# A message-passing kernel: where its visit codes are kept, and how many visits a loop body has

## The diff under test

The codes are no longer stored to DRAM. VectorE writes them into an SBUF table `vtab`, in which the codes of loop body number n, with four before and four after them, are one row of 16 on partition n modulo 128. Each engine loads its codes from that row, at a partition that is known only at run time. All bodies now have 8 visits; the loops with 16 are gone.

```diff
-U = 2 * Q
+ROW_Q = 2 * Q
+PAGE = P * Q
+PAGES = (G * (N // W + 1) + Q + PAGE - 1) // PAGE
...
-        vis = nc.dram_tensor("vis", (VMAX,), I32).ap()
+        vtab = sb("vtab", [P, PAGES * ROW_Q], I32)
...
-        def codes(eng, kind, first, n):
+        def codes(eng, kind, body, first, n):
+            c = first + LAG_ADD
+            if isinstance(body, int):
+                row = vtab[body:body + 1, c:c + n]
+            else:
+                page = nc.s_assert_within(body >> (P.bit_length() - 1), 0, PAGES - 1, ...)
+                at = nc.s_assert_within(body & (P - 1), 0, P - 1, ...)
+                row = bass.at_runtime_partition(vtab[0:1, bass.ds(page * ROW_Q + c, n)], at)
             _, got = nc.values_load_multi_w_load_instructions(
-                vis[bass.ds(first, n)].rearrange("(a b) -> a b", a=1), engines=[kind], min_val=0,
+                row, engines=[kind], min_val=0,
...
-                with act.Fori(1, n_lead) as i:
-                    visits(Q, base + i * Q, codes(act, ENG.Activation, i * Q + 1, Q))
-                with act.Fori(0, n_long) as i:
-                    first = act.snap(n_lead * Q + i * U)
-                    visits(U, base + first, codes(act, ENG.Activation, first + 1, U))
+                with act.Fori(1, n_bodies - 1) as i:
+                    visits(Q, base + i * Q, codes(act, ENG.Activation, i, 1, Q))
...
-                with pe.Fori(0, n_long) as i:
-                    first = pe.snap(n_lead * Q + i * U)
-                    visits(U, base + first, codes(pe, ENG.PE, first - LAG_SUM, U))
+                with pe.Fori(1, n_bodies - 1) as i:
+                    visits(Q, base + i * Q, codes(pe, ENG.PE, i, -LAG_SUM, Q))
...
-            with dve.Fori(0, n_blocks) as b:
...
-                stand(dve, s_vis, b * 16 + 16)
+            with dve.Fori(0, n_pages) as b:
+                for q in range(0, ROW_Q, J):
...
+                    dve.tensor_tensor(vtab[:, bass.ds(b * ROW_Q + q, J)], vsum, num, ALU.add)
...
-                with dve.Fori(0, n_long) as i:
-                    first = dve.snap(n_lead * Q + i * U)
-                    visits(U, base + first, codes(dve, ENG.DVE, first - LAG_ADD, U + LAG_ADD + 1), l)
+                with dve.Fori(1, n_bodies - 1) as i:
+                    visits(Q, base + i * Q, codes(dve, ENG.DVE, i, -LAG_ADD, Q + LAG_ADD + 1), l)
...
-            with dve.Fori(1, n_short) as i:
-                code = codes(dve, ENG.DVE, i * Q - LAG, Q + LAG)
+            with dve.Fori(1, n_bodies) as i:
+                code = codes(dve, ENG.DVE, i, -LAG, Q + LAG)
```

More of the change, by code:

```diff
@@ L65 @@
 FLOOR = 1e15
-VB = 512
-VMAX = G * (N // W + 1) + 2 * VB
-assert RING * ITS == G and LAG_ADD <= Q and PARTS * TP == NT and T0 * RW <= 512 and PAD_DST < NP and NWX >= NW
+ROW_Q = 2 * Q
+PAGE = P * Q
+PAGES = (G * (N // W + 1) + Q + PAGE - 1) // PAGE
+VMAX = PAGES * PAGE
+assert RING * ITS == G and LAG_ADD + Q + 1 <= ROW_Q and PARTS * TP == NT and T0 * RW <= 512 and PAD_DST < NP and NWX >= NW
 def build(nc, x, src, dst, et, Ws, Wd, att_s, att_d, gat_b, Wr, rel_b, gate_w, gate_b, loop_w, out):
@@ L127, in build @@
         rstd = sb("rstd", [P, NT])
-        vcode = sb("vcode", [P, J], I32)
-        vnum = sb("vnum", [P, J])
+        vtab = sb("vtab", [P, PAGES * ROW_Q], I32)
+        vnum = sb("vnum", [P, ROW_Q])
         ctl_f = sb("ctl_f", [1, 1])
-        ctl = sb("ctl", [1, 6], I32)
+        ctl = sb("ctl", [1, 4], I32)
         incl_i = sb("incl_i", [1, G], I32)
@@ L177, in build @@
         s_ctl = sem("s_ctl")
-        s_code = sem("s_code")
-        s_vis = sem("s_vis")
         s_ready = sem("s_ready")
@@ L239, in counts @@
             eng.wait_ge(s_ctl, 1)
[L240 to L244, removed]
             return (eng.value_load(ctl[0:1, 0:1], min_val=G // Q, max_val=VMAX // Q),
-                    eng.value_load(ctl[0:1, 4:5], min_val=2, max_val=3),
-                    eng.value_load(ctl[0:1, 5:6], min_val=(G // Q - 4) // 2, max_val=VMAX // U - 4))
-        def codes(eng, kind, first, n):
+                    eng.value_load(ctl[0:1, 1:2], min_val=G, max_val=VMAX),
+                    eng.value_load(ctl[0:1, 3:4], min_val=G - Q, max_val=VMAX - Q))
+        def codes(eng, kind, body, first, n):
+            c = first + LAG_ADD
+            assert 0 <= c and c + n <= ROW_Q
+            if isinstance(body, int):
+                row = vtab[body:body + 1, c:c + n]
+            else:
+                page = nc.s_assert_within(body >> (P.bit_length() - 1), 0, PAGES - 1, skip_runtime_bounds_check_because=MADE)
+                at = nc.s_assert_within(body & (P - 1), 0, P - 1, skip_runtime_bounds_check_because=MADE)
+                row = bass.at_runtime_partition(vtab[0:1, bass.ds(page * ROW_Q + c, n)], at)
             _, got = nc.values_load_multi_w_load_instructions(
-                vis[bass.ds(first, n)].rearrange("(a b) -> a b", a=1), engines=[kind], min_val=0,
+                row, engines=[kind], min_val=0,
                 max_val=(RING << 15) - 1, skip_runtime_bounds_check_because="made on chip from slot, group and window")
@@ L286, in _ @@
                              a[(GR + full_rows) * GE:E].rearrange("(p e) -> p e", p=1)).then_inc(s_edge, 16)
[L288 to L293, removed]
+            _, n_visits, _ = counts(sp)
             sp.sem_inc(s_free, RING)
@@ L348, in _ @@
                       allow_small_or_imprecise_dtypes=True).then_inc(s_const, 1)
-            pool.iota(vnum[:], [[1, J]], base=0, channel_multiplier=J,
+            pool.iota(vnum[:], [[1, ROW_Q]], base=-LAG_ADD, channel_multiplier=Q,
                       allow_small_or_imprecise_dtypes=True).then_inc(s_const, 1)
@@ L402, in _ @@
             act.dma_start(loop_sb[:], loop_w).then_inc(s_w, 16)
-            n_visits, tail = counts(act)
-            _, n_lead, n_long = bodies(act)
+            n_bodies, n_visits, tail = counts(act)
             for s, n in ((s_p, LAG), (s_pc, LAG_SUM)):
@@ L458, in _ @@
                 base = l * n_visits
-                code = codes(act, ENG.Activation, 0, Q + 1)
+                code = codes(act, ENG.Activation, 0, 0, Q + 1)
                 relu(base + 1, 0, code[0])
                 visits(Q, base, code[1:], back=False)
-                with act.Fori(1, n_lead) as i:
-                    visits(Q, base + i * Q, codes(act, ENG.Activation, i * Q + 1, Q))
-                with act.Fori(0, n_long) as i:
-                    first = act.snap(n_lead * Q + i * U)
-                    visits(U, base + first, codes(act, ENG.Activation, first + 1, U))
-                visits(Q, base + tail, codes(act, ENG.Activation, tail + 1, Q - 1), more=False)
+                with act.Fori(1, n_bodies - 1) as i:
+                    visits(Q, base + i * Q, codes(act, ENG.Activation, i, 1, Q))
+                visits(Q, base + tail, codes(act, ENG.Activation, n_bodies - 1, 1, Q - 1), more=False)
                 for b in range(LAG):
@@ L539, in _ @@
                     last.then_inc(s_set, 1)
-            n_visits, tail = counts(pe)
-            n_short, n_lead, n_long = bodies(pe)
+            n_bodies, n_visits, tail = counts(pe)
             pe.sem_inc(s_pt, LAG + 1)
@@ L596, in _ @@
                 base = l * n_visits
-                visits(Q, base, codes(pe, ENG.PE, 0, Q - LAG_SUM), back=False)
-                with pe.Fori(1, n_lead) as i:
-                    visits(Q, base + i * Q, codes(pe, ENG.PE, i * Q - LAG_SUM, Q))
-                with pe.Fori(0, n_long) as i:
-                    first = pe.snap(n_lead * Q + i * U)
-                    visits(U, base + first, codes(pe, ENG.PE, first - LAG_SUM, U))
-                code = codes(pe, ENG.PE, tail - LAG_SUM, Q + LAG_SUM)
+                visits(Q, base, codes(pe, ENG.PE, 0, 0, Q - LAG_SUM), back=False)
+                with pe.Fori(1, n_bodies - 1) as i:
+                    visits(Q, base + i * Q, codes(pe, ENG.PE, i, -LAG_SUM, Q))
+                code = codes(pe, ENG.PE, n_bodies - 1, -LAG_SUM, Q + LAG_SUM)
                 visits(Q, base + tail, code[0:Q])
@@ L664, in _ @@
             pe.wait_ge(s_mu, NT)
-            with pe.Fori(0, n_short) as i:
-                code = codes(pe, ENG.PE, i * Q, Q)
+            with pe.Fori(0, n_bodies) as i:
+                code = codes(pe, ENG.PE, i, 0, Q)
                 for k in range(Q):
@@ L771, in _ @@
             dve.tensor_single_scalar(ctl[:, 1:2], ctl[:, 0:1], Q, ALU.mult)
-            dve.tensor_single_scalar(ctl[:, 5:6], ctl[:, 0:1], -3, ALU.add)
+            dve.tensor_single_scalar(ctl[:, 2:3], ctl[:, 0:1], P - 1, ALU.add)
             dve.drain()
[L775 to L783, removed]
-            dve.tensor_copy(incl_i[:, G - 1:G], ctl[:, 1:2])
[L785 to L791, removed]
+            dve.tensor_copy(incl_i[:, G - 1:G], ctl[:, 1:2])
+            dve.tensor_single_scalar(ctl[:, 3:4], ctl[:, 1:2], -Q, ALU.add)
+            dve.tensor_single_scalar(ctl[:, 2:3], ctl[:, 2:3], P.bit_length() - 1,
```

(36 more changed lines are left out.)

## The computation

```python
for i in range(3):                                   # 4 heads of 32
    xs, xd = h @ Ws[i], h @ Wd[i]
    e  = leaky_relu(sum(xs*a_s)[src] + sum(xd*a_d)[dst], 0.2)
    ex = exp(e - segment_max(e, dst)[dst])
    h  = segment_sum(xs[src] * ex / (segment_sum(ex, dst)[dst] + 1e-16), dst) + b[i]
    if i < 2: h = relu(h)
x = layernorm(x + h)
msg  = einsum('ni,rio->rno', x, W)[rel, src] + bias[rel]
gate = sigmoid(sum(msg * gw[rel]) + gb[rel])
x = layernorm(x + relu(segment_sum(msg * gate, dst) + x @ loop_weight))
```

## Where the time went without the edit

| what | before |
|---|---|
| time, median of 3 runs | 4613.94 us |
| profiled execution, its own span | 4613.1 us |
| POOL busy | 3145.6 us (68%) |
| PE busy, at a mean granted clock of 0.779 | 2705.6 us (59%) |
| DVE busy | 2471.2 us (54%) |
| ACT busy | 1878.1 us (41%) |
| indirect DMA issues on POOL | 3136 (4 x 784) |
| chain that ended last: issue, POOL, DVE, PE | 27%, 23%, 13%, 12% of the span |

### One profiled run, no edit

The page is one execution under the profiler, slowest core; times in us unless marked ns, Lnnn a source line. Parts: engine busy times, 40 slices in busy tenths (PEclk is TensorE's granted clock), DMA queues, the critical chain, the costliest instruction groups (busy, mean ns, idle before and its releaser), DMA issues.

```text
span 4613.1 us, 82769 instructions
## 1 busy us (share of the span) xinstructions
PE 2705.6 (59%) x17143; PEld 2368.3 (51%) x17143; DVE 2471.2 (54%) x7319; ACT 1878.1 (41%) x3829; POOL 3145.6 (68%) x3276
## 2 busy tenths in 40 slices
PE   3666666666566666666656666666656454544444
PEld 2555555556455555555545555555544444444444
DVE  4566666666666556656666666666675222222224
ACT  1455555555455555555535555555554000000000
POOL 3777777775477777777367777777722777777774
PEclk7788888888788888888868888888877666666666
DMA  3222222221122222222122222222203111111111
GB/s 74 54 52 53 52 53 52 53 52 36 42 54 52 53 52 53 53 52 53 25 53 52 53 53 53 53 52 53 52 12 129 50 51 50 51 50 50 51 50 44
DMA packets 122027, 239.66 MB, mean 52 GB/s; under 512 B 51763, under 2 KB 66720, under 8 KB 121705
## 3 DMA queue, kind: packets, MB, share of 16 engines
q0 software_dynamic: 100352, 211.74, 19.6%
q1 hardware_dynamic: 18248, 22.62, 1.5%
q10 hardware_dynamic: 3104, 2.43, 0.2%
HBM read 216.77 MB, written 19.82 MB: 51 GB/s over the span
## 4 chain that ended last, share of the span: by engine, by line
issue 27%; POOL 23%; DVE 13%; PE 12%; DVEq 10%; ACTq 8%; DMA 3%; ACT 3%; SPq 1%; POOLq 0%
POOL ring L375 23%; ACTq L252 8%; PE bank L561 7%; DVEq L884 3%; DVE acc L863 3%; ACT pe_w L434 2%; PE bank L549 2%; PE bank L555 2%; DVE dist L848 2%; DMA ring<-gtab,idx_now 2%; DVE lmask L854 2%; DVEq L848 2%; DVE nmax L866 2%; DVE nmax_old L887 2%; DVEq L854 1%
## 5 line engine op out<-in xcount | busy, mean ns | idle before, releaser
L375 POOL DMA_INDIRECT ring<-xtab,idx_now x2352 | 2300.5, 978 | 763.2 <-issue 664.0
L561 PE MATMUL bank<-ring,pe_w 128*128 x7104 | 1123.5, 308 | 424.1 <-ACT pe_w L434 420.6
L561 PEld LDWEIGHTS bank<-ring,pe_w 128*128 128x128 f32 x7104 | 1001.9, 218 | 518.8 <-issue 518.2
L549 PE MATMUL bank<-ident,lmask 128*128 128x128 f32 x3552 | 639.1, 308 | 775.1 <-issue 435.2
L422 ACT ACTIVATE relu<-bank,ad 128x512 f32<-128x512 f32 x888 | 610.5, 688 | 901.1 <-PE bank L549 893.9
L375 POOL DMA_INDIRECT ring<-gtab,idx_now x784 | 761.4, 971 | 254.7 <-issue 215.8
L549 PEld LDWEIGHTS bank<-ident,lmask 128*128 128x128 f32 x3552 | 437.5, 155 | 925.9 <-DVE lmask L854 471.1
L894 DVE CUSTOM_DVE_ANT_0 nz<-bank,relu,nmax_old 128x512 f32<-128x512 f32 x888 | 662.3, 746 | 332.8 <-ACT relu L422 332.8
L561 PE MATMUL bank<-ring,lmask 128*128 x2368 | 502.9, 392 | 538.1 <-DVE lmask L1070 537.7
L561 PEld LDWEIGHTS bank<-ring,lmask 128*128 128x128 f32 x2368 | 456.4, 292 | 585.3 <-issue 581.3
L434 ACT COPY pe_w<-bank 128x512 f32<-128x512 f32 x888 | 513.0, 578 | 596.8 <-issue 393.7
(11 more groups left out here) (129 smaller groups left out, 977.6 us busy)
## 6 DMA issues: line engine op xcount, KB each, us to landing
ring<-xtab,idx_now POOLq DMA_INDIRECT x2352
gtab<-ring SPq DMA_DIRECT2D x25, 512.0 KB, 2.6
ring<-gtab,idx_now POOLq DMA_INDIRECT x784
xtab<-stage SPq DMA_DIRECT2D x15, 332.5 KB, 3.8
out_dram<-x_nm SPq DMA_DIRECT2D x4, 384.0 KB
wr_sb<-in_L_gnn_W_dram ACTq DMA_DIRECT2D x1, 512.0 KB, 13.3
relb_bc<-in_L_gnn_bias_term_dram ACTq DMA_DIRECT2D x1, 512.0 KB, 14.1
gw_bc<-n_L_gnn_gate_weight_dram ACTq DMA_DIRECT2D x1, 512.0 KB, 11.9
```

Source lines behind the costliest of these rows:

```text
L375: pool.indirect_dma_start(ring[:, k, j, 0:width], None, table, bass.IndirectOffsetOnAxis(idx_now[:, half, at:at + 1], 0)).then_inc(s_row[k ...
L549: last = pe.transpose(ps_scores[b][:, j * P:(j + 1) * P], lmask[:, b, j, :], ident[:])
L561: last = pe.matmul(ps_sum[b][:, 0:width], lhsT=weights[:, b, j, :], rhs=ring_flat[:, bass.ds(slot * (J * RW) + j * RW, width)], start=(j = ...
```

## A guess before measuring

Visits bound the attention layers before, POOL's gathers after; shorter tails save 26 to 33 us a layer, 80 to 100 us in three, with the relation layer nearly unchanged: 4525 us, range 4490 to 4585.

## Measured

Change in run time: -3.6%.

The kernel after takes 4445.16 us (median of 4 runs, 4443.42 to 4450.09). The kernel before, with a fourth run, has a median of 4613.66 us. The ratio is 0.9636, 95% interval 0.9622 to 0.9649: 168 us less. The profiled executions have spans of 4613.1 and 4441.6 us, 171.5 us apart, and that difference is divided up here.

A forecast was written before the change was run, and what follows sets the result against it.

The forecast's parts named there:

- the visits were the slower side: Attention layers before: 296 visits come to about 1073 us a layer, POOL's gathers to about 1020 us.
- loads from SBUF would make them faster than POOL: Attention layers after: some 26 us for each body of 8, so visits take 960 us a layer and POOL sets the pace.
- The tail behind the last gather: End of each attention layer: landing, three to five visits and the drain, 25 to 32 us in place of 58.
- The drain of about 10 us: End of an attention layer: last part of the tail after the last gather, put at about 10 us.
- Nothing in the change makes that shorter: POOL in each attention layer: 784 gathers of 1.30 us with idle, about 1020 us, not shortened by the change.
- The mean of 978 ns: POOL in the attention layers: time of each gather issue, with 0.32 us of idle before it.
- The relation layer is already paced by POOL: Relation layer: POOL already sets its pace; making twice the codes costs or saves a few us at the start.
- Four to six us for each head of a body: Boundary of each attention body of 8: loads, loop overhead and hand-over estimated at 4 to 6 us.

## Review

### Why the prediction was right in its main cause and wrong in its size

The kernel went from 4613.7 to 4445.2 us. The prediction was 4525 us, with 4490 to 4585 as the range: the direction was right, the gain of 168 us nearly twice the 89 us predicted. Four words are used below. A visit is the work of the engines on one group of edges and one window of nodes, and a body is one turn of an engine's loop, with 8 or 16 visits. A gather is the 784 indirect DMAs that POOL issues in a layer, and the tail is the time from the end of its last issue to the end of the layer's last addition.

- **That the visits were the slower side, held up at the heads of the loop bodies, and that loads from SBUF would make them faster than POOL: right, and shown.** This is the main cause. A body's loads went from 3.0 us on DVE, 6.7 us on ACT and 7.1 us on PE (16 visits, DRAM) to 1.1, 1.8 and 2.0 us (8 visits, SBUF); the three tails fell from 172 to 68 us. With the DRAM table kept and bodies of 8 the kernel took 4636 us; with the SBUF table and bodies of 16, 4474 us; with the SBUF table and bodies of 8 but each load issued two or three times, 4647 us. DVE's wait for ACT goes with it: 283 and 318 us in the two slow runs, 9.4 us in the one between. So it is mainly the length of the loads that counts; how many visits a body has moved the time by 0.6 to 0.75%, and with longer loads the gain was lost though no code was read from DRAM. TensorE's mean granted clock rose too, from 0.779 to 0.823, but that is not what made the visits faster: where they wait for nothing they follow each other every 2.59 us in both kernels, and with the SBUF table and bodies of 16 the tails were 22.3 us at a clock of 0.790.
- **The tail behind the last gather, predicted as 25 to 32 us in place of 58: right in kind, a little too long.** It is 22.6 to 23.0 us, and three tails give 104 us where 80 to 100 were expected. The drain of about 10 us in that sum was a guess without a row behind it.
- **"Nothing in the change makes that shorter", of POOL's gathers: wrong, and this is the step that failed.** The 2352 issues of the attention layers took 2300.5 us before and 2256.4 us after; the three gathers gave 46 us, and with the relation layer's it was 60 us of the 79 us that the forecast missed. Without them the time would have come to about 4505 us by this sum, inside the range. The mean of 978 ns had been taken as POOL's own cost, though an undisturbed issue takes 940 ns. Most of the difference is waiting for DVE: an issue that starts while DVE runs an operation with two inputs in SBUF (above all the mask of each visit) is held until that operation ends. Of the 2352 issues, 512 were over 1.0 us long before and 213 after. With one more such operation in each relation visit that layer's gather rose from 1008.5 to 1074.5 us, and 176 of the 177 issues that met it were over 1.0 us; with one of its inputs in PSUM, none of 179 was. The Trainium skill, page "SBUF — State Buffer", section "Who interferes with whom", says that a DVE instruction with two SBUF inputs contends with a GpSimd instruction that reads SBUF; these counts agree. The same section reports that `tensor_tensor` did not stall a DMA in a probe, and infers as the reason that descriptor generation needs the write interface alone. For these indirect DMAs, whose row numbers lie in SBUF, the 176 of 177 say otherwise, and the measurement decides.
- **"The relation layer is already paced by POOL": right, but that was no reason for it to stay as it was.** Its gather went from 1023.0 to 1008.5 us by the same mechanism (71 issues over 1.0 us before, 38 after), though its bodies had 8 visits in both.
- **Four to six us for each head of a body: too much.** DVE's idle time there is 1.15 us (median), and its wait for ACT, 332.8 us in all before, is 5.3 us. Before, not all of the head was loads either: after the branch of a loop of 16 visits DVE's next instruction came 2.8 us later, where with 8 visits it came after 0.24 us; bodies of 8 took that away as well. It mattered little, since POOL sets the pace anyway.

Why the meetings became rarer is read from the traces and not tried by itself. Before, DVE worked off its backlog in dense runs, a visit every 2.6 us, and two issues with their pauses take 2 x (0.94 + 0.30) = 2.48 us: POOL fell into step with DVE, and in these runs every second issue was held for 0.1 us. After, 504 us of DVE's time goes to waiting for rows to land, so its masks follow POOL's issues instead. The runs fit: with the DRAM table and bodies of 8 there were 532 issues over 1.0 us, with the loads from SBUF made longer 480, with the SBUF table and bodies of 16 312, and 213 in the kernel after.

### What to carry to other kernels

When two engines run side by side, ask which of them is behind at the end of a stage (here the visits: POOL stood idle for 62.75 us until they were done), and price what holds that one up at each turn of its loop; loads of registers do not count as busy, but they are in the trace under the sequencers. Before calling an engine's time fixed, compare the mean of its instruction with the shortest one: here the mean stood 4% above the minimum, and half of that excess, 57 of 114 us over four gathers, went with the change, a third of its gain. A table that several engines read into registers at every turn was better in SBUF than in DRAM here, by 2.9% of the time, and a load repeated as an experiment must have its values used: those that were not used were left out of the program.

### What the runs showed of the hardware

- The time of a load of several registers depends on where its first element lies, and not only on how many there are. From SBUF, 8 codes took 1.80 us (ACT, from column 5 of a row of 16) and 1.99 us (PE, column 1), but 0.60 us from column 4 (PE, relation layer); 13 codes from column 0 took 1.12 us, and 10 from column 2 took 2.35 us (both DVE). From DRAM, DVE's 21 codes from a multiple of 4 took 2.96 us, but ACT's 16 from one past a multiple of 8 took 6.75 us; PE's 8 took 1.13 us from a multiple of 8 (relation layer) and 3.63 us from three below one (bodies of 8). Columns were not varied by themselves.
- A load from the DRAM table is preceded by a load of its address of about 1.05 us; one from an SBUF partition known at run time only by two register operations (0.12 and 0.04 us on DVE).
- An indirect DMA's issue on POOL of 0.94 us becomes up to 1.46 us in the kernel after (1.48 us with the SBUF table and bodies of 16) when it starts inside a DVE operation of 0.69 us with two SBUF inputs.
- After the branch of a loop with 16 visits DVE's sequencer runs its next instruction 2.8 us later (median of 16, first layer), with either table; with 8 visits 0.24 us later. On ACT it is 0.19 and 0.11 us, on PE 0.06 us with both. The queue that carries instructions (q14) moved 2.41 MB before and 0.29 MB after. That these transfers are what DVE waits for is not shown.
